# Biases written into PSUM ahead of the expert matmuls, expert weights in three joined pieces with two places each, and another order of front and routing

## The edit

- The biases of h1 and h0 are shuffled by VectorE straight into the PSUM banks, two steps ahead, and the hidden matmuls add to them (start=False). Sixteen small matmuls open the four banks once. SiLU and the product read PSUM; the sums on VectorE and their tiles go.
- On TensorE the output step lags by three steps instead of two and stands ahead of the transposes; it goes through one output bank after the other, and each half of the output is evicted by itself.
- The weights of an expert come as sa0, sb1 (one place each) and three joined pieces of h1/h0 and output weights (two places each). The first expert's pieces are issued at attention units 40, 44, 48 and 52.
- x has eight places and is loaded ahead of the second half of the value weights and of the query and key weights; the normalisation is computed for up to four tiles at once, in another order of the front. RT3 is cut into six pieces in units 16 to 21. The tiles that receive residual rows and the sum (ob) are four instead of two.

```diff
-    o = [("LS", 0), ("LN", 0), ("LS", 1), ("LN", 1)]
-    for t in range(8):
+    o = [("LS", 0), ("NW", 0, 1), ("LN", 0), ("LS", 1), ("LS", 2), ("NW", 1, 2), ("LN", 1), ("XT", 0), ("LN", 2)]
+    o += [("V", 0, 0), ("LS", 3), ("LS", 4), ("XT", 1), ("LS", 5), ("NW", 3, 3), ("LN", 3), ("V", 1, 0)]
+    o += [("XT", 2), ("LN", 4), ("V", 2, 0), ("LS", 6), ("LS", 7), ("NW", 6, 2), ("LN", 5), ("V", 0, 1)]
+    for t in range(3, 8):
         o.append(("XT", t))
-        if t + 2 < 8:
-            o += [("LS", t + 2), ("LN", t + 2)]
-        o.append(("V", t, 0))
-    o.append(("GS",))
-    for t in range(8):
-        o.append(("V", t, 1))
+        if t < 5:
+            o.append(("LN", t + 3))
+        o += [("V", t, 0), ("V", t - 2, 1)]
+    o += [("GS",), ("V", 6, 1), ("V", 7, 1)]
...
-        fill[i] += [("LS", 8 + i), ("LN", 8 + i)]
-        fill[1 + i] += [("XT", 8 + i)]
+        fill[i] += [("LS", 8 + i)] + ([("NW", 8, 4)] if i == 3 else [])
+        fill[3 + i] += [("LN", 8 + i)]
+        fill[4 + i] += [("XT", 8 + i)]
...
-    fill[16] += [("RT3",)]
+    for i in range(6):
+        fill[16 + i] += [("RT3", i)]
...
+    wd_in = [nc.dram_tensor(f"wd{i}", [NE * 128, 12288], F32, kind="ExternalInput") for i in range(3)]
...
+    wdd = [[wex[:, (36 * q + 12 * i) * KB:(36 * q + 12 * i + 12) * KB] for i in range(3)] for q in range(2)]
+    sa0 = sb("sa0", [128, 8 * KB], BF16, 144 * KB)
+    sb1 = sb("sb1", [128, 4 * KB], BF16, 160 * KB)
...
         def y_step(s):
             b, nn = divmod(s, 4)
-            t.wait_ge(d_b[nn], 16 + (32 if nn == 0 else 16) * b)
-            if nn == 0 and b > 0:
-                t.wait_ge(s_ye, b)
+            if nn == 1:
+                t.wait_ge(d_b1, 16 + 16 * b)
             t.wait_ge(s_at, s + 1)
-            for j in range(4):
-                for h in range(2):
+            for h in range(2):
+                if nn == 0 and b > 0:
+                    t.wait_ge(s_ye, 2 * b - 1 + h)
+                for j in range(4):
                     o = j * 1024 + h * 512
-                    if nn == 0:
-                        rhs = dyn(48 * KB + o * 2)
+                    if nn == 1:
+                        rhs = sb1[:, o:o + 512]
                     else:
-                        rhs = sbn[nn][:, o:o + 512]
+                        rhs = dyn(b, 24 * KB * ((nn + 2) % 4) + 16 * KB + o * 2)
                     m = t.matmul(psav[h][:], acT[s % 3][:, j * 128:(j + 1) * 128], rhs,
                                  start=nn == 0 and j == 0, stop=nn == 3 and j == 3)
+                if h == 0 and nn == 3:
+                    m.then_inc(s_yh, 1)
             m.then_inc(s_y, 1)
...
+                m = t.matmul(dst, xTb[b % 2][:, k * 128:(k + 1) * 128], rhs, start=False, stop=k == 7,
+                             skip_group_check=True)
...
+        for bank in ph1 + ph0:
+            for k in range(4):
+                m = t.matmul(bank[:, k * 128:(k + 1) * 128], ones_bf[:], ones_bf[:], start=k == 0, stop=k == 3,
+                             skip_group_check=True)
+        m.then_inc(s_open, 1)
...
-                if s >= 2:
-                    t.wait_ge(s_act, s - 1)
+                t.wait_ge(s_b0, s + 1)
                 h_step(s, 1).then_inc(s_h0, 1)
-                if s >= 1:
-                    t_step(s - 1)
                 if nn == 2 and b + 1 < NB:
                     t.wait_ge(d_xr[(b + 1) % 3], 16 * ((b + 1) // 3 + 1))
                     if b >= 1:
...
                         m = t.transpose(psg[1][:].bitcast(BF16)[:, k * 128:(k + 1) * 128],
                                         xr[(b + 1) % 3][:, k * 128:(k + 1) * 128], id_bf[:])
                     m.then_inc(s_x, 1)
-                if s >= 2:
-                    y_step(s - 2)
+                if s >= 3:
+                    y_step(s - 3)
+                if s >= 1:
+                    t_step(s - 1)
+        y_step(NH - 3)
...
+        def route():
+            v.drain()
...
+            yield
...
+            elif n == "NW":
+                t0_, nt = it[1:]
+                mcol = mv[:, 2 * t0_:2 * (t0_ + nt):2]
+                vcol = mv[:, 2 * t0_ + 1:2 * (t0_ + nt):2]
+                rcol = rs[:, t0_:t0_ + nt]
+                ya, yc = nw[:, 0:nt], nw[:, 4:4 + nt]
...
-        def bias_rows(s):
+        def seed(bank, s, j):
             b, nn = divmod(s, 4)
-            for j in range(2):
-                for q in range(4):
-                    lane = 16 * j + 4 * nn + q
-                    v.stream_shuffle(brow[s % 2][j][:, q * 128:(q + 1) * 128], cb[b % 2][:], [lane] * 32)
+            for q in range(4):
+                lane = 16 * j + 4 * nn + q
+                m = v.stream_shuffle(bank[:, q * 128:(q + 1) * 128], cb[b % 2][:], [lane] * 32)
+            return m
 
         v.wait_ge(d_bt, 16)
         v.wait_ge(s_g, len(GEV))
         bias_block(0)
         v.drain()
-        bias_rows(0)
+        v.wait_ge(s_open, 1)
+        for s in range(2):
+            seed(ph1[s], s, 0).then_inc(s_b1, 1)
+            seed(ph0[s], s, 1).then_inc(s_b0, 1)
         for s in range(NH):
             b, nn = divmod(s, 4)
-            v.wait_ge(s_h1, s + 1)
-            if s >= 2:
-                v.wait_ge(s_sil, s - 1)
-            v.drain()
-            v.tensor_tensor(t1[s % 2][:], ph1[s % 2], brow[s % 2][0][:], ALU.add).then_inc(s_t1, 1)
             if nn == 2 and b + 1 < NB:
                 bias_block(b + 1)
-            if s + 1 < NH:
-                bias_rows(s + 1)
+                v.drain()
+            v.wait_ge(s_sil, s + 1)
+            if s + 2 < NH:
+                seed(ph1[s % 2], s + 2, 0).then_inc(s_b1, 1)
             v.wait_ge(s_h0, s + 1)
-            v.tensor_tensor(t0[:], ph0[s % 2], brow[s % 2][1][:], ALU.add)
-            v.drain()
-            v.wait_ge(s_sil, s + 1)
             if s >= 2:
                 v.wait_ge(s_t, s - 1)
-            v.tensor_tensor(act[s % 2][:], t0[:], sil[s % 2][:], ALU.mult).then_inc(s_act, 1)
+            v.tensor_tensor(act[s % 2][:], ph0[s % 2], sil[s % 2][:], ALU.mult).then_inc(s_act, 1)
+            if s + 2 < NH:
+                v.drain()
+                seed(ph0[s % 2], s + 2, 1).then_inc(s_b0, 1)
...
         def ye_step(b):
-            s.wait_ge(s_y, 4 * b + 4)
-            if b >= 3:
-                s.wait_ge(d_sc, 16 * (b - 2))
+            if b >= 2:
+                s.wait_ge(d_sc, 16 * (b - 1))
             for h in range(2):
-                m = s.activation(out=yb[b % 3][:, h * 512:(h + 1) * 512], in_=psav[h][:], func=AF.Copy,
-                                 scale=gate[:, b:b + 1])
-            m.then_inc(s_ye, 1)
+                if h == 0:
+                    s.wait_ge(s_yh, b + 1)
+                else:
+                    s.wait_ge(s_y, 4 * b + 4)
+                s.activation(out=yb[b % 2][:, h * 512:(h + 1) * 512], in_=psav[h][:], func=AF.Copy,
+                             scale=gate[:, b:b + 1]).then_inc(s_ye, 1)
 
         s.wait_ge(s_tab, 1)
         s.wait_ge(s_gd, sum(1 for x in GEV if x == "D"))
-        s.wait_ge(d_o[0], 16 * 8)
-        s.wait_ge(d_o[1], 16 * 8)
+        for i in range(4):
+            s.wait_ge(d_o[i], OBN[i])
         for q in range(NH):
             b, nn = divmod(q, 4)
-            s.wait_ge(s_t1, q + 1)
+            if nn == 3 and b >= 1:
+                ye_step(b - 1)
+            if q >= 2:
+                at_step(q - 2)
+            s.wait_ge(s_h1, q + 1)
             if q >= 2:
                 s.wait_ge(s_act, q - 1)
-            s.activation(out=sil[q % 2][:], in_=t1[q % 2][:], func=AF.Silu).then_inc(s_sil, 1)
-            if nn == 2 and b >= 1:
-                ye_step(b - 1)
-            if q >= 1:
-                at_step(q - 1)
+            s.activation(out=sil[q % 2][:], in_=ph1[q % 2], func=AF.Silu).then_inc(s_sil, 1)
...
         load_x(0)
         q.dma_start(out=cf[:], in_=cf_in[:]).then_inc(d_cf, 16)
-        for ti in range(1, 4):
+        for ti in range(1, 3):
             load_x(ti)
         q.dma_start(out=bvb[:], in_=bv_in[None, :].partition_broadcast(128)).then_inc(d_bvb, 16)
+        for ti in range(3, 8):
+            load_x(ti)
...
+                if ti == 2:
+                    q.wait_ge(s_ln, NT)
+                    load_res(4)
+                    load_res(5)
+                q.dma_start(out=out_hbm[ti * 128:(ti + 1) * 128, :], in_=ob[OBI[ti]][:]).then_inc(d_o[OBI[ti]], 16)
+                nt = [j for j in range(ti + 1, NT) if OBI[j] == OBI[ti]][:1]
+                for j in nt:
+                    q.wait_ge(d_o[OBI[ti]], obcount(ti))
+                    load_res(j)
...
     def pool_program(g):
         for h in range(2):
+            if h == 1:
+                g.wait_ge(d_x[3], 16)
             g.dma_start(out=wv[h][:], in_=wv_in[h * 128:(h + 1) * 128, :]).then_inc(d_wv[h], 16)
+        g.wait_ge(d_x[7], 16)
         for p in range(NP):
             g.dma_start(out=wqk[p][:], in_=wqk_in[p * 128:(p + 1) * 128, :]).then_inc(d_qk[p], 16)
...
```

(202 more changed lines are left out.)

250 lines of the change are left out of this document (83 added, 167 removed).

## The computation

```python
xn = (x - mean(x)) / sqrt(var(x) + 1e-5)
# attention: 16 heads of 64; windows of 256 queries, keys of the window and 128 on each side
q, k, v = split(xn @ w_qkv.T + b_qkv)
attn = softmax(q @ k.T / 8, over the valid keys) @ v
a = attn @ w_proj.T + b_proj
# experts: 8, hidden width 2048, the two best of each token
top_v, top_i = top_k(xn @ gate_w.T + gate_b, 2)
h0, h1 = xn @ w0[e].T + b0[e], xn @ w1[e].T + b1[e]
out_e = (h0 * silu(h1)) @ w2[e].T + b2[e]
f = sum over the two of softmax(top_v) * out_e
return x + a + f
```

## Where the time went without the edit

| what | before |
|---|---|
| time, median of 3 runs | 1596.47 us (1595.36 to 1628.03) |
| profiled execution, slowest core | span 1577.3 us (cores 1489.8 to 1577.3) |
| TensorE busy | 1313.9 us, 83% |
| VectorE, ScalarE, GpSimd busy | 883.0, 451.8, 579.7 us |
| indirect and cast transfers | 139.98 MB, 52.0% of 16 engines' span |
| HBM read, all cores | 1592.74 MB |

### Profiler output for the unedited kernel

The page is one execution under the profiler, slowest core; times in us unless marked ns, Lnnn a source line. Parts: engine busy times, 40 slices in busy tenths (PEclk is TensorE's granted clock), DMA queues, the critical chain, the costliest instruction groups (busy, mean ns, idle before and its releaser), DMA issues.

```text
span 1577.3 us, 27803 instructions; the slowest of 8 cores (1489.8 to 1577.3 us)
## 1 busy us (share of the span) xinstructions
PE 1313.9 (83%) x7514; PEld 623.1 (40%) x7514; DVE 883.0 (56%) x3674; ACT 451.8 (29%) x624; POOL 579.7 (37%) x558
## 2 busy tenths in 40 slices
PE   1598886999848798889988889898889888899896
PEld 0343342444424344344434434443344343444342
DVE  4425767577637565455555455646564555555553
ACT  1314323544535122222222222223222222222222
POOL 1000000000100256555555546555656464556452
PEclk8799998999989899999999999999999999999998
DMA  9524501111594678965798976697886788922121
GB/s 202 137 94 170 165 1 55 54 54 47 131 183 130 134 135 152 160 117 94 126 162 145 151 121 115 126 167 150 147 141 101 131 132 132 162 42 35 28 28 27
DMA packets 88109, 180.74 MB, mean 115 GB/s; under 512 B 61271, under 2 KB 61399, under 8 KB 78368
## 3 DMA queue, kind: packets, MB, share of 16 engines
q0 software_dynamic: 77168, 139.98, 52.0%
q1 hardware_dynamic: 10800, 38.98, 7.2%
HBM read 1592.74 MB, written 33.03 MB: 1031 GB/s over the span
## 4 chain that ended last, share of the span: by engine, by line
PE 42%; DVE 18%; DMA 13%; issue 9%; another core or an unknown queue 9%; ACT 3%; DVEq 2%; POOL 2%; ACTq 0%; SPq 0%; POOLq 0%
PE ps L527 14%; PE psav L505 10%; PE psg L368 5%; DVE brow L876 5%; DMA wex<-wa,idx_s 4%; DMA wex<-wa,idx_d 3%; PE psg L420 3%; DVE t L889 3%; PE psg L352 3%; DMA xn_scratch<-xnr 2%; DVE act L900 2%; DMA out<-ob 2%; DVE t L895 2%; ACT yb L959 2%
## 5 line engine op out<-in xcount | busy, mean ns | idle before, releaser
L527 PE MATMUL ps<-wex,xTb 128*128 (+1 forms) x2496 | 583.2, 386 | 33.9 <-DMA wex<-wa,idx_d 13.3
L527 PEld LDWEIGHTS ps<-wex,xTb 128*128 128x128 bf16 x2496 | 248.1, 100 | 351.1 <-issue 77.1
L889 DVE TENSOR_TENSOR t<-ps,brow 128x512 f32<-128x512 f32 x156 | 107.9, 692 | 404.1 <-PE ps L527 210.0
L972 ACT ACTIVATE sil<-t 128x512 bf16<-128x512 f32 x156 | 98.3, 630 | 692.6 <-DVE t L889 633.8
L876 DVE STREAM_SHUFFLE brow<-cb 128x128 f32<-128x128 f32 x1248 | 274.1, 297 | 1.7 <-issue 1.7
L1051 POOL DMA_INDIRECT wex<-wa,idx_d x228 | 230.4, 1011 | 84.6 <-issue 58.4
L505 PE MATMUL psav<-sb,acT 128*128 128x512 bf16 x936 | 236.1, 398 | 0.0
L1051 POOL DMA_INDIRECT sb<-wb,idx_s x114 | 113.7, 997 | 274.6 <-PE psav L505 166.7
L938 ACT ACTIVATE exp<-ps,c_shift 128x1024 bf16<-128x1024 f32 (+1 forms) x128 | 128.7, 1057 | 151.8 <-PE ps L446 151.0
L900 DVE TENSOR_TENSOR act<-t,sil 128x512 bf16<-128x512 f32 x156 | 108.2, 694 | 45.5 <-issue 37.2
L1056 POOL DMA_INDIRECT xr<-xn_scratch,tok_g x39 | 39.2, 1006 | 239.6 <-PE psg L368 229.3
(11 more groups left out here) (161 smaller groups left out, 1000.3 us busy)
## 6 DMA issues: line engine op xcount, KB each, us to landing
xs<-x SPq DMA_DIRECT2D x16, 512.0 KB, 5.6
xTc<-xTc SPq DMA_DIRECT2D x8, 1024.0 KB, 6.3
ob<-x SPq DMA_DIRECT2D x16, 512.0 KB, 4.0
out<-ob SPq DMA_DIRECT2D x16, 512.0 KB, 2.7
wex<-wa POOLq DMA_DIRECT2D x4, 2048.0 KB
wqk<-wqk POOLq DMA_DIRECT2D x8, 512.0 KB, 37.2
xn_scratch<-xnr SPq DMA_DIRECT2D x16, 256.0 KB, 2.2
wex<-wa,idx_d POOLq DMA_INDIRECT x228
```

Of the source, the lines that this page charges most:

```text
L527: m = t.matmul(dst, xTb[b % 2][:, k * 128:(k + 1) * 128], rhs, start=k == 0, stop=k == 7)
L889: v.tensor_tensor(t1[s % 2][:], ph1[s % 2], brow[s % 2][0][:], ALU.add).then_inc(s_t1, 1)
```

## Forecast, written ahead of the run

The prediction took the kernel to be bound by three stretches that leave TensorE short of work, the expert stage above all. It summed 1596 - 118 - 25 - 12 - 22 = 1419 and predicted 1420 us, 1365 to 1485 with 8 chances in 10.

## Measured

Run time went down by 4.9%.

The kernel after the change took 1516.62 us (median of 4 runs, 1513.19 to 1521.09) against 1595.99 before: a ratio of 0.951, with an interval of 0.945 to 0.957. The prediction was 1420.

A forecast was written before the change was run, and what follows sets the result against it.

The forecast's parts named there:

- four savings: Expert stage 118 us net, front 25, routing in six pieces 12, residual rows in front of a projection 22.
- a forecast of 118: Expert stage: 148 us saved over 39 blocks, less 30 given back for waits on weights.
- 27.1 us per block: Expert stage before the change: (1577 - 520)/39, set against about 23.3 for a block's matmuls and transposes.
- 148 us: Expert stage over 39 blocks: bias sums out of the chain, lagging transposes and eviction by halves.
- 30 us given back for weights: Expert stage: taken off the 148 us, since experts with few blocks will wait for weights.
- a stage one seventh shorter: Expert stage after the change: brings the DMA engines' share from 0.82 to 0.93.
- the routing lump: Routing in one lump held TensorE for 18.1 us; six pieces save 12 of it.
- the residual rows: A projection waited 22.3 us for them behind the first expert's weights; staggered loads and four places save 22.
- The front: Start of the kernel, DMA engines full for 60 us: x first and batched statistics should save 25.
- 59: Savings ahead of the expert stage: front 25, routing 12 and residual rows 22 us.
- 207 us: Savings before the 30 given back: expert stage 148, front 25, routing 12, residual rows 22 us.

## Afterwards

### Why the prediction was wrong

Forecast were 1420 us from four savings; measured were 1516.62 against 1595.99. The direction held, the size was under half (79 us for 176), and the main cause of what was gained was not in the forecast. On the slowest cores of the two profiles the expert stage, from first to last hidden matmul, went from 1031 to 1001 us: 29 us for a forecast of 118.

**The main cause.** The 79 us are a long die that is gone, and the main cause of that is fewer indirect transfers on GpSimd: 8 weight transfers per block instead of 12, by joining each expert's pieces. With 12, signals between the engines come late on the cores of one die (TensorE's signal to a bias sum by some 5 us in one pair of timelines), and those cores set the time (1577 us against 1490 to 1512 on the others). The number of transfers is shown by runs that move no weights at all: the kernel before took 1608.5 us with 12 transfers per block and 1469.85 with 8, while the cores of the other die stayed at 1450 to 1462; the kernel after took 1374.89 with 8, and 1410 to 1606 in four runs with 12. With weights, cutting the joined pieces into two transfers each (14 per block, the same bytes) gave 1561.7 instead of 1516.62, while the cores of the other die stayed at 1493 to 1505.

The number is not all of it. Without weights and with 8 transfers, one core of the kernel after the change still waited 372.2 us on late signals and took no longer than the others, so the looser chain takes up late signals as well. How the 79 us divide between fewer transfers and the looser chain is not shown. Nor is it shown whether the number itself counts or what a transfer leaves on the queues even without data (88109 packets on a core with 12 per block, 66220 with 8), and what inside the chip makes the signals late was not found.

**Step that failed first: 27.1 us per block taken as the pace of the pipeline.** The expert stage was read on the slowest core, and 148 us were to come out of its chain of bias sums. On an untouched core of the same trace the first and last hidden matmuls stand at 526.9 and 1469.4 us, 942.5 us or 24.2 per block. The rest of the 27.1 was the long die. Without weights such a core needed 900 us from first to last hidden matmul before (535.1 to 1435.3) and 859 after (489.7 to 1348.3): biases through PSUM, the lagging transposes and the split eviction were worth 42 us together, not 148 (their shares were not measured apart). The chain does what was meant: without weights TensorE is busy for 854.63 of 859 us, and with them its wait for the product fell from 56.8 to 3.8 us. Most of those 56.8 were a symptom of late signals, since untouched cores waited only 6.6 to 7.4 us for the product before.

**Step that failed second: 30 us given back for weights.** The mechanism was right, the size was not: without weights the kernel after the change took 1374.89 us, so they cost it 142. An untouched core of the kernel before lost 42 (942.5 us from first to last hidden matmul against 900). The difference, about 100 us, is more than three times the 30. The forecast compared the mean share of the DMA engines (0.82, put at 0.93 after the change; with a stage one seventh shorter it comes to 0.96) with 1, but the kernel waits for landing within a window: a piece is issued after its last use in one block and every transfer issued so far must have landed before the piece's first use in the next, three steps or 16.5 us later, although the bytes are for the next expert. A 3 MB piece landed after some 21 us. With hidden and output parts fetched apart, and two of the three output parts a block later, untouched cores took 1422 to 1442 us instead of 1493 to 1514, with waits for weights of 47 to 59 us instead of 90 to 111. Each wait also costs clock: 16 matmuls after one took 5.77 us instead of 3.62, at a granted clock of 0.50, the lower level.

The Trainium skill, "DMA: Bandwidth & Descriptors", section "Measured (HBM→SBUF, 128 partitions, SWDGE, issued from GpSimd)", gives each core about 358 GB/s when both cores of an HBM domain stream. As an estimate from that page, the 6.29 MB that a piece has as float32 in HBM would take 17.6 us; the trace's 21 us, with a gather and a scatter near it, is longer, and the measurement decides. The Trainium skill, in the same page's section "Why a DMA increments its semaphore by 16 and not by 1", also says that when two transfers in flight share a semaphore a wait can pass before the first has landed. That is a reason to let the wait cover all transfers issued so far; no run here shows a wait one block later.

**Step that failed third: routing and residual rows counted twice.** TensorE's wait of 18.1 us, given to the routing lump, stands at 472.9 us of the trace, right behind VectorE's wait of 22.3 us for residual rows at 469.8: one event. The routing lump was another wait, of 17.00 us, by a projection at 277.4 us, right behind VectorE's work on the routing tables. After the change the 17.00 is gone, and the residual wait is still there at 459.6 us, 14.15 us on VectorE and 11.1 on TensorE, with staggered loads and four places. So routing gave 17 instead of 12, and the residual rows about 7 instead of 22.

**The front gave half.** The first query matmul came at 92 to 100 us before and comes at 82 to 84 after, some 13 us for a forecast of 25; TensorE still waits 21.9 us for the transposed rows. In all, the expert stage starts near 491 us instead of 527 to 538, about 40 us for 59.

**The sum, on an untouched core.** About 40 us ahead of the expert stage and 42 in its chain, less 80 to 100 more for weights: about nothing, as the spans show. On the long die the lost time of about 80 us goes away, and 1596 - 80 is the measured 1516. So the direction held in part by luck: the savings that were forecast at 207 us came to about 80, the waits for weights took these back, and what was left is a term that was not in the sum.

### What to carry to other kernels

Read all cores before pricing a stage: if one die is longer, a stage's pace comes from the other die, and the difference is a term of its own, with its own cause. Count the indirect transfers that GpSimd issues, also those whose rows are all out of range, since four of them per block cost the kernel before 139 us here; fewer and larger ones helped even where they made the data later (1516.62 us against 1561.7). For a prefetch, compare the time to land with the time between issue and the wait that covers it, not the mean share of the DMA engines with 1.

### What the runs showed that was not expected

- Transfers that move no data are not free: 38 blocks with 4 more of them made the kernel before 139 us longer (1469.85 to 1608.5), on cores of one die only. In the first profile of that kernel the long cores were 0 to 3, in the later ones 4 to 7.
- Late signals cost by the slack of the chain. Without weights, 395 to 519 us of idle time that ended on them lengthened cores of the kernel after by 4 to 53 us with 12 transfers per block, and 209 to 372 us on three cores lengthened none with 8; 278 to 382 us lengthened those of the kernel before by 40 to 145 with 12.
- A long core loses twice. Without weights, 52 of the 140 us by which a long core's expert stage exceeded an untouched one's were longer matmuls, at a mean granted clock of 0.95 against 1.00; the rest was idle time.
- Shuffles that write PSUM are as fast as those that write SBUF: a mean of 291 ns for 128x128 after against 297 before.
